# Chunked cross-attention, two layers: the waits of attention moved in front of the last quarter of the scores

### Which function is being tuned?

```python
def chunk_attn(ctx, W_in, b_in, W_out, b_out):          # per chunk of 64 tokens and head of 32
    q, k, v = split(ctx.T @ W_in.T + b_in)
    attn = softmax(q @ k.T / sqrt(32) + where(mask > 0, 0, -1e9))
    return ((attn @ v) @ W_out.T + b_out).T * mask
for layer in (0, 1):
    out = chunk_attn(ctx, *weights[layer]) + x
    x = (out - mean(out, time)) * rsqrt(var(out, time) + 1e-5)
```

### What was edited?

The three waits of an attention and the increment behind them become a function of their own, `can_attend`. Where scores stand ahead of an attention (units 0 to 125), it is called inside the scores, in front of the last of the four groups `p` (32 of 128 products). For the last two attentions it is called directly in front of them, as before. No matmul is changed, and none changes its place among the others.

```diff
+            def can_attend(u):
+                if exists(u + 2, UNITS):
+
+                    pe.wait_ge(softT_stored, 2 * u + 3)
+                else:
+
+                    pe.wait_ge(o_lo_stored, 2 * u)
+                    pe.wait_ge(softT_stored, 2 * u + 2)
+                pe.wait_ge(v_moved, 64 * (u + 1))
+                pe.sem_inc(pe_waited)
+
+            def score(u, then=None):
                 pe.wait_ge(q_stored, 2 * u + 2)
                 pe.wait_ge(k_stored, 2 * u + 2)
...
                 for p in range(PAIRS):
+                    if p == PAIRS - 1 and then is not None:
+                        can_attend(then)
                     for g in range(KT):
...
             def attend(u, l):
-                if exists(u + 2, UNITS):
-
-                    pe.wait_ge(softT_stored, 2 * u + 3)
-                else:
-
-                    pe.wait_ge(o_lo_stored, 2 * u)
-                    pe.wait_ge(softT_stored, 2 * u + 2)
-                pe.wait_ge(v_moved, 64 * (u + 1))
-                pe.sem_inc(pe_waited)
                 for p in range(PAIRS):
...
-                score(u)
+                score(u, u - 2 if exists(u - 2, UNITS) else None)
                 if exists(u - 2, UNITS):
                     attend(u - 2, l)
...
-            score(UNITS - 1)
-            for u in (UNITS - 3, UNITS - 2):
-                attend(u, u % 2)
+            score(UNITS - 1, UNITS - 3)
+            attend(UNITS - 3, 1)
+            can_attend(UNITS - 2)
+            attend(UNITS - 2, 0)
...
+            can_attend(UNITS - 1)
             attend(UNITS - 1, 1)
```

More of the change, by code:

```diff
@@ L334, in fill_out @@
                        w_filled)
-            def score(u):
+            def can_attend(u):
[7 more added lines that the diff above has]
+            def score(u, then=None):
                 pe.wait_ge(q_stored, 2 * u + 2)
```

### What did one profiled run look like?

How to read it: one execution, slowest core, us unless ns; L and a number is a source line. 1 busy time by engine, 2 the same in 40 slices (tenths; PEclk the granted TensorE clock), 3 DMA queues, 4 the chain that set the end, 5 groups by cost and what they waited for, 6 DMA issues and landing times.

```text
span 2067.0 us, 103914 instructions
## 1 busy us (share of the span) xinstructions
PE 2009.6 (97%) x44544; PEld 1729.7 (84%) x44544; DVE 1563.5 (76%) x1997; ACT 1371.7 (66%) x1855; POOL 1443.3 (70%) x745
## 2 busy tenths in 40 slices
PE   6899999999999999999999999999999999999994
PEld 5788888888888888888888888888888888888883
DVE  4667777877777877777777777777778778777776
ACT  4556666666676676676676676666666666766765
POOL 4566677676677677677676776776767776776764
PEclk9999999999999999999999999999999999999997
DMA  3233333333333343342343333333333333323423
GB/s 115 66 94 91 81 94 107 96 114 97 105 114 92 106 119 87 107 124 86 105 121 91 104 117 96 104 112 91 114 105 97 114 96 106 115 89 109 120 75 128
DMA packets 246424, 212.21 MB, mean 103 GB/s; under 512 B 48768, under 2 KB 180352, under 8 KB 246400
## 3 DMA queue, kind: packets, MB, share of 16 engines
q1 hardware_dynamic: 246400, 211.88, 35.2%
HBM read 111.16 MB, written 33.55 MB: 70 GB/s over the span
## 4 chain that ended last, share of the span: by engine, by line
PE 88%; POOL 3%; DVE 3%; issue 3%; ACT 1%; DMA 0%; POOLq 0%; DVEq 0%; ACTq 0%; SPq 0%
PE scores L286 32%; PE proj L286 32%; PE scores L350 9%; PE att L391 8%; PE att L369 4%; PE proj L369 3%; POOL res L839 1%; POOL soft L822 1%; DVE total L643 1%; POOL soft L816 1%; ACT soft L488 1%; DVE stats L669 0%; DVE o_lo L618 0%; POOL rstd L848 0%; ACT res L505 0%
## 5 line engine op out<-in xcount | busy, mean ns | idle before, releaser
L816 POOL TENSOR_TENSOR soft<-soft,top 128x1024 f32<-128x1024 f32 x256 | 488.2, 1907 | 410.5 <-DVE top L639 410.5
L822 POOL TENSOR_TENSOR soft<-soft,inv_total 128x1024 f32<-128x1024 f32 x256 | 488.4, 1908 | 130.0 <-DVE inv_total L647 129.9
L631 DVE TENSOR_TENSOR soft<-scores,key_neg 128x1024 f32<-128x1024 f32 x256 | 312.3, 1220 | 190.6 <-PE scores L350 153.7
L643 DVE TENSOR_REDUCE total<-soft 128x16 f32<-128x1024 f32 x256 | 312.3, 1220 | 66.2 <-ACT soft L488 58.9
L286 PE MATMUL proj<-ctx_hi,w_in_lo 128*128 128x512 f32 x1024 | 336.8, 410 | 10.7 <-DVE w_in_lo L728 10.7
L484 ACT ACTIVATE softT<-att 128x1024 f32<-128x1024 f32 x128 | 131.2, 1025 | 295.6 <-PE att L369 295.6
L286 PE MATMUL proj<-ctx_lo,w_in_hi 128*128 128x512 f32 x1024 | 322.5, 396 | 1.5 <-issue 1.5
L286 PE MATMUL proj<-ctx_hi,w_in_hi 128*128 128x512 f32 x1024 | 322.8, 396 | 0.0
L639 DVE TENSOR_REDUCE top<-soft 128x16 f32<-128x1024 f32 x256 | 312.4, 1220 | 8.8
L488 ACT ACTIVATE soft<-soft 128x1024 f32<-128x1024 f32 x256 | 270.6, 1057 | 51.6 <-POOL soft L816 49.2
L499 ACT ACTIVATE o_hi<-att,bias_in 128x512 fp32r<-128x512 f32 x254 | 161.0, 685 | 211.8 <-PE att L391 211.8
(11 more groups left out here) (56 smaller groups left out, 3441.4 us busy)
## 6 DMA issues: line engine op xcount, KB each, us to landing
v<-v_new SPq DMA_DIRECT2D x512, 128.0 KB, 2.5
ctx_raw<-ctx_dram SPq DMA_DIRECT2D x64, 512.0 KB, 5.4
mask<-mask_dram SPq DMA_DIRECT2D x128, 256.0 KB, 3.4
x_raw<-x_dram SPq DMA_DIRECT2D x64, 512.0 KB, 4.0
out_dram<-res SPq DMA_DIRECT2D x64, 512.0 KB, 2.7
key_mask<-mask_dram SPq DMA_DIRECT2D x128, 64.0 KB, 2.7
res<-w_in_t_dram SPq DMA_DIRECT2D x2, 768.0 KB, 5.8
res<-w_out_t_dram SPq DMA_DIRECT2D x2, 256.0 KB, 4.8
```

The costliest lines, as they stand in the source:

```text
L631: nc.vector.tensor_tensor(soft[l][:, hf].rearrange("p r c g k -> p r (c g k)"), scores[:, :, hf * cols:(hf + 1) * cols], key_neg[:, hf].re ...
L643: nc.vector.reduce_sum(total[:, l, hf, :], per_softmax(soft[l][:, hf]), AX.X).then_inc(totalled, 1)
L816: nc.gpsimd.tensor_tensor(per_softmax(soft[l][:, hf]), per_softmax(soft[l][:, hf]), top[:, l, hf, :].unsqueeze(2).to_broadcast([P, SOFTMAX ...
L822: nc.gpsimd.tensor_tensor(per_softmax(soft[l][:, hf]), per_softmax(soft[l][:, hf]), inv_total[:, l, hf, :].unsqueeze(2).to_broadcast([P, S ...
```

### What were the times without the change?

| | |
|---|---|
| time, median of 3 | 2069.11 us (2068.19 to 2069.13) |
| profiled execution, its own time | 2069.09 us |
| its span in the profile | 2067.0 us |
| PE busy | 2009.6 us (97%), 44544 matmuls |
| PEld busy | 1729.7 us (84%) |
| DVE, ACT, POOL busy | 1563.5, 1371.7, 1443.3 us |
| granted TensorE clock, mean | 0.991 |
| chain that ended last | PE 88%, POOL 3%, DVE 3%, issue 3% |

### What was expected?

TensorE was taken to bound the kernel, busy 2009.6 of 2067.0 us. A gap in the scores less a possible return at the seam summed to 0 to +5 us, likeliest +1.5 us: 2070.6 us, range 2058 to 2082.

### Faster or slower?

Run time stayed within half a per cent, up by 0.49%.

The kernel takes 2079.53 us (median of six, 2078.18 to 2080.39) against 2069.08 us before, 1.0049 of it with a 95% interval of 1.0037 to 1.0061: slower by 10.5 us, or 83 ns for each of the 126 attentions whose waits were moved. That is under 1%, but clear of the noise. The profiled execution took 2080.39 us.

What follows compares the result with a forecast made beforehand.

Steps and rivals of the forecast that it cites:

- second rival: Middle of scores: waits, now hidden behind the shape change, come into the open, 0.1 us x 126, 2082 us; slower 0.32.
- TensorE alone sets the time, with 126 units of about 15.6 us: Whole kernel: TensorE busy 2009.6 of 2067.0 us; every nanosecond in its stream counts about 126 times.
- nothing real is waited for in either place: Middle of scores and seam: copy ends 1014.23, last quarter starts near 1014.70; only satisfied waits move.
- most of the seam of 0.2 us is not the waits and stays: Between scores and attention: 0.19 us over usual spacing, 24 us in all, mostly change of tile shape.
- the moved instructions open a gap of 10 to 50 ns in the middle and give back as much at the seam: Scores and seam: gap of some 10 to 50 ns, maybe as much returned; 0 to +40 ns a unit.

### Why was the prediction right in its range and too low in its sum?

Measured is 10.5 us slower, 0.5% (1.0037 to 1.0061). The prediction gave 2070.6 us as the likeliest (1.5 us slower, from a sum of 0 to 5), with a range of 2058 to 2082 that held the 2079.53 us. That the range held is owed to its second rival, which came near to what happened.

**The main cause.** In the middle of the scores, a stream of short products whose weight loads start 10 ns apart, TensorE's queue now has to work off three instructions of its own, which stood between scores and attention before: two of register arithmetic, which seem to work out the values to wait for from the loop counter, and one that waits and increments. From start to start they take 110, 97 and 75 ns, the first stands 64 ns ahead of the last load, and the weight loads stop for the rest, 218 ns in place of some 10. Nothing is really waited for. Two of the three left a gap of 121 ns, and with them the kernel with the moved waits took 2067.44 us against 2070.28 of the kernel before in the same runs: the loss was gone. One alone left 13 ns, whether it was a bare increment or, in the two units behind the loop, carried both waits. That instructions in the middle are the cause is shown by experiment. That it is their number and not the testing of semaphores is read from these traces: no kernel was run that keeps both waits in the loop without the register arithmetic.

**That TensorE alone sets the time, with 126 units of about 15.6 us: right.** 90 ns more between fixed points of a unit, times the 124 units of the loop, is 11.2 us; 10.5 were measured.

**That nothing real is waited for in either place: right.** The copy ended 0.35 us ahead of the gap, and in the two units behind the loop the same waits let the stream pass.

**That most of the seam of 0.2 us is not the waits and stays: right.** With no waits in it, the seam between scores and attention was 201 ns instead of 219. With one wait taken from the kernel before it was 198. That the change of tile shape is what takes the 200 ns is still argued, though: no kernel was run in which this seam had one shape on both sides. The trace of the kernel before speaks for it: at the three changes of shape of a unit the loads stand 207, 219 and 198 ns apart, between the two halves of the transposes, which have one shape, 57 ns. The Trainium skill says in "TensorEngine Tiling (Array Packing)", Key Properties, that changing the tiling mode drains the engine; the seam that stays at 198 to 201 ns agrees with it.

**That the moved instructions open a gap of 10 to 50 ns in the middle and give back as much at the seam: wrong, and this is the step that failed.** The gap was 218 ns, of which 80 were caught up, so 128 ns were lost; given back were 18 ns at the seam and 18 in the attention, together 36. (The prediction also counted three waits and an increment; in these units two waits are worked off, and what it did not count is the register arithmetic.) The term was sized from the two halves of the transposes, between which three such instructions stand too and no gap is seen. But there the loads start 31 ns apart on average, and the last of the three starts 276 ns ahead of the load behind it, 219 ns before the first half's last load: the queue is far enough ahead to work them off while loads still start. In the scores, at 10 ns a load, the first of the three starts only 64 ns ahead of the last load. The Trainium skill gives 50 to 100 ns for reading a semaphore's value from a sequencer ("Advanced Engine Details and Errata", Miscellaneous Facts, Network/Comms). No run here shows such a price for a wait: the instruction with two waits and the bare increment both took 76 ns to the next load.

**That the waits might have hidden behind the change of shape and come into the open, 2082 us: right in kind, with some luck in its number.** Seam and instructions overlap rather than add: at the seam the same instruction was worth 3181 - 3144 = 37 ns a unit, in the middle 3271 - 3174 = 97 ns. But the 0.1 us that this rival charged was half of the seam, and the 90 ns measured are something else: a gap 208 ns over the usual spacing, less 80 caught up and 36 given back.

**What the prediction didn't have: catching up.** Behind the gap the products start 7 ns apart. With 32 products behind, 80 ns came back, for the gap of 218 as for that of 121 ns, and 105 for that of 134 with the increment left out. With the waits only 8 products before the end of the scores none came back, and the kernel took 2093.11 us: the cost does not fall steadily towards the seam, and 8 products ahead of it was the worst place tried. Why the scores there lost some 50 ns more than the gap stays open; they lose them even in the two units where one instruction opens no more than 14 ns.

### What carries over to other kernels?

In a stream of short matmuls count the instructions of their own that stand in the queue, not the waits. A wait for a value that hangs on the loop counter brought register arithmetic with it, an instruction more each time; a bare increment forces a wait into an instruction of its own. Leave such a group at a seam where the engine stops anyway, and don't spread it into the stream. Better is one wait less: look for waits that another wait implies. Another way is suggested by the traces but was not run: where the values were already worked out, or were plain numbers, both waits and the increment took one instruction, and that cost nothing with 32 products behind it. Before sizing such instructions, take the spacing of the very stream they are put into, from start to start, and how far the queue runs ahead there; a slower stream hides what a fast one shows.

### What did the runs show of the hardware that was not expected?

- Three instructions of their own in TensorE's queue (two of register arithmetic, one with a wait and an increment) in the middle of a stream of short products stopped the weight loads for 218 ns, two for 121 or 134 ns, one for 13 ns.
- Such an instruction took 75 or 76 ns to the next load with no wait, one wait or two satisfied waits on it.
- Behind such a gap the loads of 64-column products started 7 ns apart, while they average 1324 / 127 = 10.4 ns over the whole of the scores. The same is seen at the start of the scores: the first 32 intervals take 227 ns, the next 32 take 400.
- PE's busy time rose by 12.7 us though no matmul was added: gaps of 0.2 us, shorter than the 0.217 us that a matmul of the scores is modelled at, are counted as busy.
